# Segment sums on one Trainium2 core: running sums copied into PSUM ahead of the matmuls and back

## The chip, the cores and the metric

One core of a Trainium2 chip runs the whole program in one launch. The metric is device time in microseconds (us). The matrix engine is called PE below, the vector engine DVE, the scalar engine ACT, GpSimd POOL, and the queue of plain loads and stores SP.

## What is computed

A graph network step on 1250 nodes of 512 features and 20000 edges sorted by destination. First a mixture of four two-layer convolutions with a residual and a layer norm gives `x_mid`; the change leaves this part alone. Then comes the message step, which it touches:

```
x1 = x_mid[src].reshape(-1, 16, 32);  x2 = edge_attr.reshape(-1, 16, 32)
contrib = coeff[p] * x1[:, i1[p]] * x2[:, i2[p]]            # 64 paths p
edge_out[:, i3[p]] += contrib
out[dst] += edge_out                                        # segment sum over edges
result = layernorm(x_mid + out)
```

## The kernel before

The message step is `messages_block`. It turns the sum round: for each of the 64 paths it sums the bare products x1*x2 over the edges of a node into SUM (1250 nodes in 10 windows of 128 rows, 64 paths of 32 columns), and only at the end multiplies by the coefficient and adds into the output segment (`combine`).

The edges are cut into 160 tiles of 125, eight tiles to a group, 20 groups. The 64 paths are cut into 4 chunks of 16 paths (512 columns). So there are 80 chunks, numbered k = 4g + c for group g and path chunk c, and every engine goes through them in this order:

- POOL (`gather`, line 654) gathers a group's rows of `x_mid` with eight indirect DMAs into one half of X1; SP loads the edge rows into X2.
- DVE (`products`, line 724) writes the chunk's products into PR, which has two halves, one per chunk in turn: 16 multiplications, line 744. Before it may overwrite a half, PE must be done with the chunk two before.
- ACT (`onehot`, line 785) builds for each group and each window that it touches a one-hot matrix S (node of each edge): eight Square instructions (line 790) and one Relu (line 794).
- PE (`window`, line 871) sums. Because edges are sorted, a group touches one or two windows here (three or more are allowed for). For each chunk and window PE first clears a PSUM bank with a bf16 matmul of zeros (line 876), then adds one fp32 matmul per tile that touches the window (line 882; each shows as two instructions of 512 columns, each with its weight load), then closes with a one-column matmul (line 883) that raises `sums_ps`. Tests on flag bits skip the tiles that do not touch the window.
- DVE (`add_sums`, line 704) adds each finished bank to SUM (line 713), for chunk k-2 just before the products of chunk k; so the products wait behind this addition. Ahead of chunk 2, DVE also waits there for the clearing of SUM, which POOL finishes last (line 670; the wait is line 737).

After the last products SP fetches the `x_mid` rows for the residual over X1 (line 644), and DVE runs `combine` (line 763, 128 instructions) with the additions of the last two chunks between, then `normalize`.

Of the kernel before, what the change touches and what calls it, by code (L numbers as in the profile page):

```python
# [14 lines left out]
P = 128  # L15
# [8 lines left out]
EP = 125  # L24
# [537 lines left out]
def messages_block(nc, dram, keep):  # L562

    ctx = ExitStack()
    with ctx:
# [12 lines left out]
        SQ = sb("SQ", [P, G, P], BF16)  # L578
        IDX = sb("IDX", [P, 2, G], I32)
        bits = sb("bits", [1, NG, NT + 1], I32)  # L580
# [20 lines left out]
        idx_ready, waited_p, waited_v, waited_a = sem("idx_ready"), sem("waited_p"), sem("waited_v"), sem("waited_a")  # L601
# [4 lines left out]
        squares, squares_read, first_ready, second_ready, extra_ready = sem("squares"), sem("squares_read"), sem("first_ready"), sem("second_ready"), sem("extra_ready")  # L606

        sums_ps, sums_read = sem("sums_ps"), sem("sums_read")
# [5 lines left out]
        PAIRS = NT * NG * NC  # L614

# [60 lines left out]
        def _(dve):  # L676
            step = Chain(dve, chain_v)

            for credit in (sums_read, sums_ps):
                dve.sem_inc(credit, 2)  # L680
# [7 lines left out]
            nc.vector.memset(bits[:, :, :], 0)  # L688
# [4 lines left out]
            step(nc.vector.tensor_reduce(packed, spread, AX.X, ALU.add))  # L693
            step(nc.vector.tensor_copy(bits[:, :, 0:NT].rearrange("p g w -> p w g"), packed))
# [4 lines left out]
            pairs = dve.alloc_register("pairs_v")  # L699
            span = [dve.alloc_register(f"span_v{i}") for i in range(2)]  # L700
            dve.reg_mov(pairs, 0)
            windows_of(dve, span, 0)

            def add_sums(c):

                lo, hi = bounds(dve, span)
                with dve.Fori(lo, hi) as w:
                    at = dve.snap(pairs, min_val=0, max_val=PAIRS)

                    dve.wait_ge(sums_ps, at + 3)
                    acc = SUM[:, bass.ds(w, 1), c * CW:(c + 1) * CW]
                    nc.vector.tensor_tensor(acc, acc, ps[:, bass.ds((w % 2) * NC + c, 1), :], ALU.add).then_inc(sums_read, 1)  # L713
                    dve.reg_add(pairs, pairs, 1)

# [8 lines left out]
            def products(g, half, turn):  # L724
                if half == 0:
                    paths[0] = load_paths(0)
                for c in range(NC):
                    off = paths[0]

                    if c < 2 and half == 0:
                        with dve.If(turn > 0):
                            add_sums(c + 2)
                    else:
                        if c == 2 and half == 0:
                            with dve.If(turn < 1):
                                dve.wait_ge(sum_zeroed, 3)
                                dve.sem_inc(waited_v, 1)
                        add_sums((c + 2) % NC)
                    if c == 0:  # L740
                        dve.wait_ge(x1_loaded[half], turn * (16 * G) + 16 * G)
                        dve.wait_ge(x2_loaded[half], turn * 16 + 16)
                    for j in range(PC):
                        ins = nc.vector.tensor_tensor(PR[0:EP, c % 2, :, j * EXT:(j + 1) * EXT], X1[0:EP, half, :, bass.ds(off[j], EXT)], X2[half][0:EP, :, bass.ds(off[PC + j], EXT)], ALU.mult)  # L744
                    ins.then_inc(products_ready, 1)

                    if (half, c) != (1, NC - 1):
                        paths[0] = load_paths((c + 1) % NC)
                    if c == 1:
                        windows_of(dve, span, g)  # L750

            groups(dve, products)

# [24 lines left out]
        def _(act):  # L778
            made, before, done, ahead_g = (act.alloc_register(name) for name in ("made_a", "pairs_before", "pairs_done", "ahead_g"))
            span = [act.alloc_register(f"span_a{i}") for i in range(2)]  # L780
            ahead = [act.alloc_register(f"ahead_a{i}") for i in range(2)]
            act.reg_mov(made, 0)
            act.reg_mov(before, 0)

            def onehot(g, w, slot, which, ready):

                at = act.snap(made, min_val=0, max_val=PAIRS)
                for j in range(G):
                    ins = nc.scalar.activation(SQ[0:EP, j, :], iota_w[0:EP, bass.ds(w * P, P)], ACT.Square, bias=negdst[0:EP, bass.ds(g * G + j, 1)])  # L790
                ins.then_inc(squares, 1)
                act.wait_ge(squares, at + 1)
                act.sem_inc(waited_a, 1)
                nc.scalar.activation(S[0:EP, slot, which, :, :], SQ[0:EP, :, :], ACT.Relu, bias=1.0, scale=-1.0).then_inc(ready, 1)

                act.drain().then_inc(squares_read, 1)
                act.wait_ge(squares_read, at + 1)
                act.reg_add(made, made, 1)

            def group_onehots(g, slot):  # L800

                windows_of(act, ahead, g)
                lo, hi = bounds(act, ahead)
                onehot(g, lo, slot, 0, first_ready)
                with act.If(hi - lo > 1):
                    act.reg_add(done, ahead[0], 1)
                    onehot(g, act.snap(done, min_val=1, max_val=NT - 1), slot, 1, second_ready)
# [8 lines left out]
            act.sem_inc(waited_a, 1)  # L816
            group_onehots(0, 0)

            def group(g, half, turn):
                windows_of(act, span, g)  # L820
                lo, hi = bounds(act, span)
                for c in range(NC):

                    act.wait_ge(products_ready, (g + 2) * NC + c + 1)
                    act.wait_ge(sums_ps, act.snap(before, min_val=0, max_val=PAIRS) + 2)
                    act.sem_inc(waited_a, 1)
                    if c == 0 and half == 0:
                        group_onehots(g + 1, 1)
                    if c == 0 and half == 1:  # L830
                        with act.If(turn < NG // 2 - 1):
                            act.reg_add(ahead_g, turn * 2, 2)
                            group_onehots(act.snap(ahead_g, True, min_val=2, max_val=NG - 2), 0)
                            act.sem_inc(waited_a, 1)
                    with act.If(hi - lo > 2):

                        with act.Fori(lo + 1, hi) as w:
                            act.reg_add(before, before, 1)
                            act.wait_ge(sums_ps, act.snap(before, min_val=0, max_val=PAIRS) + 2)
                            act.sem_inc(waited_a, 1)  # L840
                            onehot(g, w, half, 1, extra_ready)
                        act.sem_inc(waited_a, 1)
                    with act.If(hi - lo < 3):
                        with act.If(hi - lo > 1):
                            act.reg_add(before, before, 1)
                        act.reg_add(before, before, 0)
                    act.reg_add(before, before, 1)

            groups(act, group)

# [123 lines left out]
```

## Time and profile before

| | us |
|---|---|
| three runs | 1718.02 to 1719.98, median 1719.12 |
| the profiled execution, its own time | 1717.0 |
| its span, first to last instruction | 1715.1 |
| message step in it, from its first products to the end | 1028.4 to 1715.1 |
| PE busy over the span | 1590.3 (93%) |
| DVE busy | 864.1 (50%) |
| POOL busy | 353.8 (21%) |
| ACT busy | 225.1 (13%) |

The times below are counted from the start of the span. In the rows, "x16" is a run of 16 like instructions shown as one, the first number is the start, the second how long the run lasted, and what stands in square brackets is the idle time of that engine just before, with what ended it. The ends of matmuls are modelled: a row of one matmul contains a tail that the next one overlaps, so distances between starts are used.

### The profile page before, as it was taken

To read this page: it belongs to the slowest core of one execution; us is meant where nothing else is said; L and a number is where in the kernel's file an instruction comes from. 1 tells how busy PE (TensorE), PEld (TensorE's weight loads), DVE (VectorE), ACT (ScalarE), POOL (GpSimd) and SP (SyncE) were. 2 spreads that over 40 slices of the span, in tenths; PEclk is the share of its full clock that TensorE was granted. 3 is DMA by queue.
4 is the path that set the end of the run, shared out by engine and by line. 5 is a ranking of instruction groups with operands and counts; after the bars stand their busy time and mean duration, and the time that the engine had idled before them with its cause. 6 is when DMAs were issued, how large, how long until landed. Compare 5 with 4: busy or idle time off the path is not lost. (4 is left out here: it accounts for less than half of the span.)

```text
span 1715.1 us, 24746 instructions
## 1 busy us (share of the span) xinstructions
PE 1590.3 (93%) x6724; PEld 896.9 (52%) x6725; DVE 864.1 (50%) x2285; ACT 225.1 (13%) x465; POOL 353.8 (21%) x233
## 2 busy tenths in 40 slices
PE   7999999999999999999999927999999999999960
PEld 6988755565466545565466503444444444444420
DVE  7988512101111112101111236888888888888778
ACT  2011001011001111011001120102011221211100
POOL 0000000001001100001001156536354543533200
PEclk8999999999999999999999968999999999999985
DMA  2000101001010011001020033445444453543401
GB/s 65 0 0 0 57 1 56 1 1 57 0 56 1 1 56 55 1 1 57 0 104 1 25 101 103 146 133 157 125 149 135 130 147 108 150 132 106 141 13 60
DMA packets 71995, 112.93 MB, mean 66 GB/s; under 512 B 26955, under 2 KB 27206, under 8 KB 71882
## 3 DMA queue, kind: packets, MB, share of 16 engines
q1 hardware_dynamic: 36042, 70.40, 12.1%
q0 software_dynamic: 35840, 41.15, 8.7%
q8 instruction: 55, 0.90, 0.2%
q14 instruction: 58, 0.48, 0.1%
HBM read 106.18 MB, written 5.18 MB: 65 GB/s over the span
## 5 line engine op out<-in xcount | busy, mean ns | idle before, releaser
L882 PE MATMUL psb<-PR,S 125*128 125x512 f32 x1352 | 603.5, 595 | 1.1 <-issue 0.9
L882 PEld LDWEIGHTS psb<-PR,S 125*128 125x128 f32 x1352 | 255.1, 190 | 276.3 <-issue 273.5
L399 DVE TENSOR_TENSOR BIASED<-ps,BB 128x512 f32<-128x512 f32 x80 | 55.4, 692 | 493.3 <-PE ps L539 493.3
L662 POOL DMA_INDIRECT X<-x_mid,IDX x160 | 287.3, 1796 | 61.0 <-issue 43.7
L206 POOL TENSOR_TENSOR X<-X,GATED 128x512 f32<-128x512 f32 x40 | 50.8, 1270 | 944.4 <-ACT GATED L248 944.4
L744 DVE TENSOR_TENSOR PR<-X 125x256 f32 x640 | 218.2, 422 | 0.0
L744 DVE TENSOR_TENSOR PR<-X,shared_kept 125x256 f32 x640 | 217.9, 423 | 0.0
L491 PE MATMUL ps<-AT,HH 128*128 128x512 f32 (+1 forms) x600 | 208.5, 362 | 5.6 <-DVE large L367 2.9
L491 PE MATMUL ps<-AT,HL 128*128 128x512 f32 (+1 forms) x600 | 204.8, 355 | 0.0
L528 PE MATMUL ps<-W,shared_kept 128*128 128x512 f32 x320 | 140.7, 592 | 0.9 <-DVE shared_kept L378 0.9
L528 PE MATMUL ps<-W,AG 128*128 128x512 f32 x320 | 141.2, 594 | 0.0
L539 PE MATMUL ps<-W,H1T 128*128 128x512 f32 x320 | 140.6, 592 | 0.0
L539 PE MATMUL ps<-W,XT 128*128 128x512 f32 x320 | 140.6, 592 | 0.0
L713 DVE TENSOR_TENSOR SUM<-SUM,psb x116 | 79.8, 688 | 115.9 <-PE psb L883 101.9
L790 ACT ACTIVATE SQ<-shared_kept,dstF_kept 125x128 bf16 x232 | 70.9, 388 | 486.4 <-issue 434.0
L491 PEld LDWEIGHTS ps<-AT,HH 128*128 128x128 f32 x600 | 114.0, 190 | 24.1 <-issue 8.5
L491 PEld LDWEIGHTS ps<-AT,HL 128*128 128x128 f32 x600 | 114.0, 190 | 17.5 <-issue 1.9
L469 PE MATMUL ps<-H1T,W 125*128 125x128 bf16 x1960 | 122.6, 220 | 0.0
L469 PEld LDWEIGHTS ps<-H1T,W 125*128 125x128 bf16 x1960 | 119.2, 98 | 2.1 <-issue 0.4
L361 DVE TENSOR_SCALAR W<-W,srcF 125x1280 bf16<-125x1280 f16 x196 | 108.3, 552 | 16.7 <-PE ps L470 16.3
L417 DVE TENSOR_TENSOR AG<-ps,INV 128x512 f32<-128x512 f32 (+1 forms) x48 | 28.9, 603 | 158.6 <-PE ps L491 158.6
L528 PEld LDWEIGHTS ps<-W,shared_kept 128*128 128x128 f32 x320 | 60.7, 190 | 77.1 <-issue 77.1
(130 smaller groups left out, 902.9 us busy)
## 6 DMA issues: line engine op xcount, KB each, us to landing
shared_kept<-in_edge_attr SPq DMA_DIRECT2D x10, 2000.0 KB
X<-in_edge_attr SPq DMA_DIRECT2D x10, 2000.0 KB
W<-in_Wl SPq DMA_DIRECT2D x8, 1024.0 KB, 5.1
W<-in_Wr SPq DMA_DIRECT2D x8, 1024.0 KB, 5.4
X<-x_mid,IDX POOLq DMA_INDIRECT x160, 7.0
X<-in_x SPq DMA_DIRECT2D x2, 1024.0 KB, 8.9
BB<-in_bl SPq DMA_DIRECT2D x8, 256.0 KB, 5.9
x_mid<-XT SPq DMA_DIRECT2D x2, 1024.0 KB, 4.2
```

What stands on the lines that cost most here:

```text
L206: nc.gpsimd.tensor_tensor(X[:, t, :], X[:, t, :], GATED[:, t % 2, :], ALU.add).then_inc(y_added, 1)
L361: nc.vector.tensor_scalar(ohs[0:EP, j, :], iota16[0:EP, :], srcF[:, bass.ds(b * BLK + j, 1)], None, ALU.is_equal)
L399: nc.vector.tensor_tensor(BIASED[:, t % 2, :], ps[:, t % 2, :], BB[:, l, :], ALU.add).then_inc(dense_read, 1)
L469: nc.tensor.matmul(ps[:, half * 4 + s // 4, (s % 4) * P:(s % 4 + 1) * P], ohs[0:EP, j, s * P:(s + 1) * P], ohd[0:EP, j, :], start=False, s ...
L491: mm = nc.tensor.matmul(ps[:, bank, 0:nt * P], part[:, s, k * P:(k + 1) * P].bitcast(dt), counts[:, s, t0 * P:(t0 + nt) * P], start=(s == ...
L528: mm = nc.tensor.matmul(ps[:, u, :], agg[:, k, (a + u) * P:(a + u + 1) * P], WL[:, k, :], start=(k == 0), stop=False)
L539: mm = nc.tensor.matmul(ps[:, u, :], own[:, k, (a + u) * P:(a + u + 1) * P], WR[:, k, :], start=False, stop=(k == KT - 1))
L662: nc.gpsimd.indirect_dma_start(out=X1[0:EP, half, j, :], out_offset=None, in_=dram["x_mid"], in_offset=bass.IndirectOffsetOnAxis(ap=IDX[0: ...
L713: nc.vector.tensor_tensor(acc, acc, ps[:, bass.ds((w % 2) * NC + c, 1), :], ALU.add).then_inc(sums_read, 1)
L744: ins = nc.vector.tensor_tensor(PR[0:EP, c % 2, :, j * EXT:(j + 1) * EXT], X1[0:EP, half, :, bass.ds(off[j], EXT)], X2[half][0:EP, :, bass ...
L790: ins = nc.scalar.activation(SQ[0:EP, j, :], iota_w[0:EP, bass.ds(w * P, P)], ACT.Square, bias=negdst[0:EP, bass.ds(g * G + j, 1)])
L882: nc.tensor.matmul(bank, onehot, PR[0:EP, c % 2, j, :], start=False, stop=True, skip_group_check=True)
```

## The change

PSUM banks now carry the running sum itself. ACT copies the SUM columns of the coming chunk into a bank (`seed`), PE adds the tiles' matmuls on top, and ACT copies the bank back into SUM (`store`). The first window of a group always uses banks 0 to 3, the second banks 4 to 7. PE clears all eight banks once at the start and no more; PE's line 876 and DVE's `add_sums` are gone. PE takes the second window first and goes through the tiles from the upper half down; only the first window's close raises `chunk_done`, which DVE and ACT wait for. ACT builds one-hots in two halves of four tiles, since SQ is half as large.

```
-                nc.tensor.matmul(bank, zero16[0:EP, :], zrow16[0:EP, :], start=True, stop=True)
-                for tiles in (range(0, G // 2), range(G // 2, G)):
+                for tiles in (range(G // 2, G), range(G // 2 - 1, -1, -1)):
...
                 for c in range(NC):
                     pe.wait_ge(first_ready, g + 1)
+                    pe.wait_ge(seeded, g * NC + c + 1)
                     pe.wait_ge(products_ready, (g + 2) * NC + c + 1)
-                    window(g, c, lo, half, 0, flags[half][0])
+                    pe.sem_inc(waited_t, 1)
                     with pe.If(hi - lo > 1):
                         with pe.If(hi - lo < 3):
...
+                            window(g, c, other_bank[:, c, :], half, 1, flags[half][1])
...
+                    window(g, c, first_bank[:, c, :], half, 0, flags[half][0]).then_inc(chunk_done, 1)
...
+            for b in range(2 * NC):
+                last = nc.tensor.matmul(ps[:, b, :], zero16[0:EP, :], zrow16[0:EP, :], start=True, stop=True)
+            last.then_inc(cleared, 1)
```

On DVE:

```
-                    if c < 2 and half == 0:
-                        with dve.If(turn > 0):
-                            add_sums(c + 2)
-                    else:
-                        if c == 2 and half == 0:
-                            with dve.If(turn < 1):
-                                dve.wait_ge(sum_zeroed, 3)
-                                dve.sem_inc(waited_v, 1)
-                        add_sums((c + 2) % NC)
+                    dve.wait_ge(chunk_done, g * NC + c + 1)
+                    dve.sem_inc(waited_v, 1)
...
-            combine(0, 0, PC // 2)
-            add_sums(2)
-            combine(0, PC // 2, PC)
-            combine(1, 0, PC)
-            add_sums(3)
-            combine(2, 0, PC)
-            combine(3, 0, PC)
+            for c in range(NC):
+
+                dve.wait_ge(stored, (NG - 1) * NC + c + 1)
+                combine(c, 0, PC)
```

On ACT (`group`: at chunk k it stores chunk k-1 and seeds the same columns for the next group; at c = 0 it also builds the next group's one-hots; the wait for the cleared SUM now stands here):

```
+            def store(k, c, slot):
...
+                act.wait_ge(chunk_done, k + 3)
...
+                        nc.scalar.copy(columns(second_of(span[slot]), c), other_bank[:, c, :])
...
+                nc.scalar.copy(columns(lo, c), first_bank[:, c, :]).then_inc(stored, 1)
+                act.wait_ge(stored, k + 1)
...
+            def seed(c, slot):
...
+                        nc.scalar.copy(other_bank[:, c, :], columns(second_of(span[slot]), c))
...
+                nc.scalar.copy(first_bank[:, c, :], columns(lo, c)).then_inc(seeded, 1)
...
+                    else:
+                        act.wait_ge(sum_zeroed, 3)
+                        act.sem_inc(waited_a, 1)
+                        with act.If(turn > 0):
+                            store(g * NC - 1, NC - 1, 1)
+                            seed(NC - 1, 0)
```

`seeded` and `chunk_done` start with credits of 4 and 2, so the first group needs no seed and the first two chunks no predecessor.

```order
L892 ISA [waits first_ready]
L874 ISA [waits products_ready]
L876 MATMUL psb<-shared_kept 128x512
L878 REGISTER_ALU
L878 COMPARE_AND_BRANCH
L880 REGISTER_ALU
L880 COMPARE_AND_BRANCH
L882 MATMUL psb<-PR,S 128x512
```

and the same place in the changed kernel:

```order
L917 ISA [waits first_ready]
L918 ISA [waits seeded]
L920 REGISTER_ALU [waits products_ready]
L920 COMPARE_AND_BRANCH
L921 COMPARE_AND_BRANCH
L906 COMPARE_AND_BRANCH
L908 REGISTER_ALU
L908 COMPARE_AND_BRANCH
L910 MATMUL psb<-PR,S 128x512
```

The clearing matmul that came straight after the wait is gone; the tests on the number of windows now stand ahead of the first tile's matmul.

DVE's instructions ahead of a chunk's products (group 0, chunk 1), before the change:

```order
L732 COMPARE_AND_BRANCH
L621 ISA
L708 UNCONDITIONAL_BRANCH
L708 ISA
L713 ISA [waits sums_ps]
L713 ISA
L713 TENSOR_TENSOR SUM<-SUM,psb 128x512
L714 ISA
L708 COMPARE_AND_BRANCH
L732 UNCONDITIONAL_BRANCH
L744 ISA
L744 TENSOR_TENSOR PR<-X,shared_kept 125x8x32
```

and in the changed kernel, from the end of the products of the chunk before:

```order
L724 ISA
L724 TENSOR_TENSOR PR<-X,shared_kept 125x8x32
L706 TENSOR_LOAD path_kept
L718 REGISTER_ALU
L724 ISA [waits chunk_done]
L724 TENSOR_TENSOR PR<-X,shared_kept 125x8x32
```

The loop with the addition is gone, and the first multiplication itself waits for PE.

## Rows read from the trace of the kernel before

**Rows 1.** Stretches of the message step; PEclk is the granted clock.

```profile
core 0: us, PE busy (x) PEld busy (x) DVE busy (x) ACT busy (x) POOL busy (x), PEclk, DMA share, GB/s
...
1058.70:1062.00 3.30, 3.30 (x5) 1.37 (x6) 3.30 (x10) 0.00 (x0) 0.00 (x0) 0.50 0.01 2
...
1075.00:1103.00 28.00, 28.00 (x72) 12.52 (x71) 24.22 (x68) 3.50 (x9) 12.18 (x8) 1.00 0.41 125
1254.00:1300.00 46.00, 46.00 (x118) 20.37 (x117) 39.01 (x111) 8.05 (x19) 18.81 (x12) 1.00 0.43 133
```

**Rows 2.** PE's groups of instructions: the clearing matmuls.

```profile
L876 PE MATMUL psb<-shared_kept 125*128 125x512 bf16 x116 | 44.1, 380 | 46.9 <-DVE PR L744 46.4 <-issue 0.5
```

**Rows 3.** Timeline of PE, two chunks of one window.

```profile
1082.36 7.03 PE L882 MATMUL psb<-PR,S 125*128 125x512 f32 x16
1089.22 0.17 PE L883 MATMUL psb<-shared_kept 125*128 125x1 bf16 x1
1089.25 0.38 PE L876 MATMUL psb<-shared_kept 125*128 125x512 bf16 x1
1089.47 7.03 PE L882 MATMUL psb<-PR,S 125*128 125x512 f32 x16
```

**Rows 4.** Timeline of PE, gate logits: fp32 weight loads, 4 moving columns each.

```profile
17.88 0.94 PE L450 MATMUL ps<-GW,XT 128*128 128x4 f32 x7 [0.46 <-ACT XT L215]
...
20.36 1.15 PE L450 MATMUL ps<-GW,XT 128*128 128x4 f32 x9
```

**Rows 5.** Groups of PE's weight loads (PEld).

```profile
L882 PEld LDWEIGHTS psb<-PR,S 125*128 125x128 f32 x1352 | 255.1, 190 | 276.3 <-issue 273.5
```

**Rows 6.** Timeline, start of the message step: PE, POOL and DVE.

```profile
1043.57 0.17 PE L883 MATMUL psb<-shared_kept 125*128 125x1 bf16 x1
...
1050.67 0.17 PE L883 MATMUL psb<-shared_kept 125*128 125x1 bf16 x1
1058.69 0.61 PE L876 MATMUL psb<-shared_kept 125*128 125x512 bf16 x1 [7.85 <-DVE PR L744]
1059.18 8.81 PE L882 MATMUL psb<-PR,S 125*128 125x512 f32 x16
...
1075.18 7.10 PE L882 MATMUL psb<-PR,S 125*128 125x512 f32 x16
...
1044.81 6.95 POOL L670 MEMSET SUM<- 128x8192 f32 x1
...
1052.48 0.69 DVE L713 TENSOR_TENSOR SUM<-SUM,psb  x1 [13.29 <-POOL SUM L670]
```

**Rows 7.** Timeline, DVE and a weight load around the chunks of rows 3.

```profile
1089.73 0.69 DVE L713 TENSOR_TENSOR SUM<-SUM,psb  x1 [1.08 <-PE psb L883]
1090.33 5.45 DVE L744 TENSOR_TENSOR PR<-X 125x256 f32 x16
...
1096.47 0.30 PEld L882 LDWEIGHTS psb<-PR,S 125*128 125x128 f32 x2
```

**Rows 8.** Timeline of POOL: one gather beside products, the next alone.

```profile
1031.85 8.42 POOL L662 DMA_INDIRECT X<-x_mid,IDX  x1 [0.30 <-issue]
1040.58 1.21 POOL L662 DMA_INDIRECT X<-x_mid,IDX  x1 [0.31 <-issue]
```

**Rows 9.** Timeline of ACT: the one-hots of one window.

```profile
1221.51 2.45 ACT L790 ACTIVATE SQ<-shared_kept,dstF_kept 125x128 bf16 x8 [23.61 <-PE psb L883]
1224.08 1.06 ACT L794 ACTIVATE S<-SQ 125x1024 f32<-125x1024 bf16 x1
```

**Rows 10.** ACT's groups: copies of 512 columns out of PSUM.

```profile
L257 ACT COPY H1T<-ps 128x512 f32<-128x512 f32 x40 | 23.0, 584 | 188.4 <-PE ps L515 188.4
```

**Rows 11.** Timeline, last group: PE's two windows of chunk 78, DVE's last products.

```profile
1642.13 1.88 PE L882 MATMUL psb<-PR,S 125*128 125x512 f32 x4
...
1644.09 6.17 PE L882 MATMUL psb<-PR,S 125*128 125x512 f32 x14
...
1642.39 0.69 DVE L713 TENSOR_TENSOR SUM<-SUM,psb  x1 [1.58 <-PE psb L883]
1642.99 5.45 DVE L744 TENSOR_TENSOR PR<-X 125x256 f32 x16
```

**Rows 12.** DVE's groups from 1645 us to the end.

```profile
L763 DVE SCALAR_TENSOR_TENSOR X<-SUM,coef_kept,X 128x160 f32 x128 | 38.4, 380 | 7.5 <-DMA X<-x_mid 4.1 <-DVE X L763 1.9 <-issue 1.4
...
L713 DVE TENSOR_TENSOR SUM<-SUM,psb x4 | 2.8, 688 | 0.6 <-DVE X L763 0.6
```

**Rows 13.** Timeline of DVE: `combine` of a whole chunk, after a load of 16 offsets.

```profile
1665.48 9.56 DVE L763 SCALAR_TENSOR_TENSOR X<-SUM,coef_kept,X 128x160 f32 x32 [0.97 <-DVE X L763]
```

More of the change, by code:

```diff
@@ L698, in _ @@
             nc.vector.memset(SUM[:, 1:ZV, :], 0.0).then_inc(sum_zeroed, 1)
[L699 to L714, printed above, removed]
             def load_paths(c):
@@ L778, in _ @@
         def _(act):
-            made, before, done, ahead_g = (act.alloc_register(name) for name in ("made_a", "pairs_before", "pairs_done", "ahead_g"))
-            span = [act.alloc_register(f"span_a{i}") for i in range(2)]
-            ahead = [act.alloc_register(f"ahead_a{i}") for i in range(2)]
+            made, extras, ahead_g, other = (act.alloc_register(name) for name in ("made_a", "extras_a", "ahead_g", "other_a"))
+            span = [[act.alloc_register(f"span_a{h}_{i}") for i in range(2)] for h in range(2)]
@@ L782, in _ @@
             act.reg_mov(made, 0)
[L783 to L798, printed above, removed]
+            for r in [extras] + span[1]:
+                act.reg_mov(r, 0)
@@ new lines, in second_of, with onehot @@
+            def second_of(span):
+                act.reg_add(other, span[0], 1)
+                return act.snap(other, min_val=1, max_val=NT - 1)
+            def onehot(g, w, slot, which):
+                for part in range(2):
+                    at = act.snap(made, min_val=0, max_val=2 * PAIRS)
+                    tiles = slice(part * (G // 2), (part + 1) * (G // 2))
+                    for j in range(G // 2):
+                        ins = nc.scalar.activation(SQ[0:EP, j, :], iota_w[0:EP, bass.ds(w * P, P)], ACT.Square, bias=negdst[0:EP, bass.ds(g * G + tiles.start + j, 1)])
+                    ins.then_inc(squares, 1)
+                    act.wait_ge(squares, at + 1)
+                    act.sem_inc(waited_a, 1)
+                    last = nc.scalar.activation(S[0:EP, slot, which, tiles, :], SQ[0:EP, :, :], ACT.Relu, bias=1.0, scale=-1.0)
+                    last.then_inc(squares_read, 1)
+                    act.wait_ge(squares_read, at + 1)
+                    act.sem_inc(waited_a, 1)
+                    act.reg_add(made, made, 1)
@@ L800, in group_onehots @@
             def group_onehots(g, slot):
-                windows_of(act, ahead, g)
-                lo, hi = bounds(act, ahead)
-                onehot(g, lo, slot, 0, first_ready)
+                lo, hi = bounds(act, span[slot])
                 with act.If(hi - lo > 1):
-                    act.reg_add(done, ahead[0], 1)
-                    onehot(g, act.snap(done, min_val=1, max_val=NT - 1), slot, 1, second_ready)
+                    with act.If(hi - lo < 3):
+                        onehot(g, second_of(span[slot]), slot, 1)
+                    act.reg_add(made, made, 0)
@@ L849, in _ @@
+                    extra_windows(g, c, half)
             groups(act, group)
+            store(NG * NC - 1, NC - 1, 1)
             for i, (t0, nt) in enumerate(SPANS):
```

120 lines of the change are left out of this document (71 added, 49 removed).

## The prediction

> **What bounds the kernel now.** I read the views in this order: busy time by stretch, PE's groups, the timeline of two neighbouring chunks, then the two ends of the message step.
>
> In the message step PE is the bound: over two stretches it is busy 28.00 of 28.00 and 46.00 of 46.00 us at the full 2.4 GHz, DVE 24.22 and 39.01 [rows 1]. Inside it, one chunk of one window lasts from 1082.36 to 1089.47, 7.11 us: 6.86 from the first tile's matmul to the closing one, 0.25 from the close over the clear to the next tile's matmul [rows 3]. There are 116 clears [rows 2] in 80 chunks, so 36 chunks (nine groups) have two windows, the last group among them [rows 11], and 44 have one.
>
> Two places are not bound by PE. At the start PE stops for 7.85 us after chunk 1, because DVE, before the products of chunk 2, waits 13.29 us for POOL's clearing of SUM [rows 6]; PE then starts again at half clock, 0.50 or 1.2 GHz [rows 1]. At the end, from the last products on, DVE is the path: 128 `combine` instructions of 38.4 us and four additions of 2.8 us [rows 12].
>
> **The change part by part.** The sum is made against the profiled execution's own 1717.0 us (span 1715.1); the median of the runs, 1719.12, lies 2.1 above it.
>
> *Start.* DVE no longer waits for POOL there; products of chunk 2 need only chunk 0, closed at 1043.57 [rows 6]. They would run from some 1044.1 to 1049.6, before PE closes chunk 1 at 1050.67. So PE goes on without the stop and at full clock. Before, chunk 4's first tile stood at 1075.18. Now, chunks 2 and 3 follow the close at 1050.67 with 0.11 + 6.86 = 6.97 us each (the 0.11 is the next term), so chunk 4 starts near 1050.67 + 2 x 6.97 + 0.11 = 1064.7: **10.5 us** gained. The wait moves to ACT, ahead of the next group's one-hots, its first store and seed. POOL ends at 1044.81 + 6.95 = 1051.8; one-hots cost 2.45 + 1.06 us [rows 9], in two halves with one more handover, say 4.5; a store and a seed 0.58 each [rows 10] with a wait between. That is done by about 1059, and PE wants it at 1064.7: 5 us in hand.
>
> *Clears.* From chunk 4 to chunk 77, whose close starts the last products, there are 116 - 4 - 4 = 108 windows. Each loses the 0.25 us from close to first tile, but not for nothing: the clear also covered the first tile's fp32 weight load. The one-column close is too short to do so. What an uncovered load costs shows where the moving side has 4 columns: nine instructions last 1.15 us, seven 0.94 [rows 4], so 0.105 us each; with the column work 0.11. I take it as the price: 0.25 - 0.11 = 0.14 per window, **14.8 us** (0.137 unrounded). The bounds: the load's whole row, 0.190 [rows 5], gives 0.06 per window, 6.5 us; no exposure (0.03, as for the bf16 load of the clear in rows 3) gives 0.22, 23.8 us. I choose 0.11 because those rows are the only ones where such loads follow short matmuls at full clock.
>
> *Whether DVE keeps up.* Before, from a close (1089.22) DVE's addition starts 0.51 later, the products another 0.60 later and last 5.45 [rows 7]; the first tile's weights are loaded at 1096.47, 0.69 after the products end. Without the addition the round is 0.51 + 5.45 + 0.69 = 6.65 us, against PE's new 6.97. PE's sequencer loses the clear from the path between wait and first tile but gains the tests on the number of windows, at most three more instructions; at about 0.12 each (four sequencer steps within the 0.69) that leaves the round at or under 7.0. So it fits, barely. New waits queue nothing else: behind PE's wait for the seed stand only its own tiles.
>
> *ACT.* Per group of two windows two one-hots (9 us), 8 stores and 8 seeds of 0.58 (9.4 us) and some 0.3 us for each wait on its own store: about 22 us, while PE needs 4 x 7.95 = 31.8. A seed is wanted three chunks, over 20 us, after the store it follows. I cost it at nothing; the cover is those three chunks. POOL's gathers and SP's loads are triggered by the products as before, and earlier.
>
> *The order of windows and tiles.* PE's idle "issue" time at clears is 0.5 us in all [rows 2]; I book zero for skipping tiles in another order (bounds: 1.5 gained, 2 lost).
>
> *End.* The last products start straight after chunk 77's close instead of after its addition: 0.6 us [rows 11]. The four additions (2.8) and the idle time before them (0.6) go; five loads of offsets become four. The gaps before `combine` instructions without the DMA's 4.1 are 3.4 [rows 12]; three gaps of 0.97 [rows 13] and a longer first load come in their place, 3.2. **4.2 us** in all. `combine` of chunks 78 and 79 waits for ACT's stores, which follow PE's end (1658.5 before, some 25 us earlier now) by a microsecond, long before DVE gets there.
>
> Sum: 10.5 + 14.8 + 4.2 = 29.5, so 1717.0 - 29.5 = 1687.5 in the profiled execution and 1719.1 - 29.5 = 1689.6 at the median, which is my forecast: 1689.6.
>
> **The rivals.**
>
> *The load is hidden all the same.* Weight loads run beside matmuls everywhere in this trace; if the next tile's load slips ahead of the close, each window gains 0.22, in all 9.0 more: 1680.6. Against it: the clear's own small load was not ahead either, it begins with the close. The Trainium skill ("TensorE: Matmul & The Clock Gate", Step-by-step: what each phase is for) says that PE's queue pulls the next load ahead of running matmuls when it goes to the background buffer; by that rule, with the buffer free, the time is this rival's. Here the close itself holds weights of its own. Chance 0.12.
>
> *The load is exposed whole, or DVE's round binds.* At 0.06 a window the sum is 8.3 less, 1697.9. If the round stays at 7.11 us, the 40 one-window chunks from 4 to 77 gain nothing, 5.5 less: 1695.1. For it: 6.65 to 7.0 against 6.97 is close. Chance 0.18 together.
>
> *POOL's clearing of SUM collides with DVE's products.* Before, it ran while DVE stood still. Now products of chunks 2 and 3 run beside it. One of POOL's indirect DMAs took 8.42 us beside products, 1.21 alone [rows 8], so the two do hinder each other. If the clearing (6.95) and the products exclude one another, DVE is 5 to 7 us late once, and PE may fall to half clock (8.81 against 7.10 us a chunk): 5 to 8.5 us of the first term go, 1694.6 to 1698.1. The Trainium skill ("SBUF — State Buffer", Who interferes with whom) holds that a DVE instruction with two SBUF inputs hinders only GpSimd instructions that read SBUF, and a clearing only writes; by that the forecast stands. No row shows the pair together. Chance 0.15.
>
> *ACT becomes the bound: slower.* Everything rests on ACT's 22 us a group of two windows. Its copies into PSUM and its jumps over skipped code are in no row. It decides from 31.8 us on; at 36 us, if each of the 16 copies cost 0.9 more, nine groups lose 9 x 4.2 = 38 us, more than the gain: 1689.6 + 38 = 1728, slower than before. Against it: copies out of PSUM take 0.58 [rows 10]. Chance 0.04.
>
> *The change does nothing*, because something else paces the chunks: the full PE rows speak against it. Chance 0.02.
>
> **How the numbers follow.** The forecast, 1689.6, has the rest, 0.49. Two of these at once push to 1706 or to 1679. The range leaves out ACT as bound, no effect and the coincidences of two: 1680 to 1699. About 0.2% (3.4 us) is what a measurement of this kernel can tell from no change. All cases but the last two are faster by more: 0.94; within it 0.02; slower 0.04.
>
> **What would show it.** Right: PE without a gap from chunk 0's start to the last close at full clock; 7.0 us between first tiles of one-window chunks; 0.11 us between close and first tile; DVE's products ending before PE wants them; no DVE wait for POOL; ACT busy well under PE's time and never named as what PE waits for. Wrong: gaps on PE ended by ACT's seeds; POOL's clearing much longer than 7 us or DVE's products of chunk 2 or 3 longer than 5.45; a period that stays at 7.1.

## The result and the profile after

| | before | after |
|---|---|---|
| median of four runs, us | 1719.55 | 1689.71 (1689.32 to 1689.96) |
| ratio, 95% interval | | 0.9827 (0.981 to 0.9844) |
| span of the profiled execution | 1715.1 | 1687.9 |

The forecast was 1689.6. The medians moved by 29.84 us, the profiled executions by 27.2 in span. A match to 0.1 us is luck: the median of the kernel before was 0.43 higher in these runs than the 1719.12 that the forecast started from, and the terms below don't match that well. Four stretches of the two traces can be laid beside each other, cut at the same events:

| stretch | before | after | gained | forecast |
|---|---|---|---|---|
| span's start to first products of the message step | 1028.43 | 1030.07 | -1.64 | 0 |
| first products to chunk 4's first tile | 46.75 | 36.79 | 9.96 | 10.5 |
| from there to the close of chunk 77 | 566.71 | 551.44 | 15.27 | 14.8 |
| from there to the end of `combine` | 55.82 | 52.13 | 3.69 | 4.2 |

The first row is work that the change doesn't touch. One group of gate matmuls there, 80 of line 450, took 13.92 us in the trace of before and 15.53 in this one (timeline of PE, the changed kernel):

```profile
18.27 15.53 PE L450 MATMUL ps<-GW,XT 128*128 128x4 f32 x80 [0.46 <-ACT XT L215]
```

In the traces of the experiments below it takes from 14.06 to 16.54, whatever was changed; the mean granted clock of this stretch is 0.63 where it took 13.92 and 0.52 where it took 16.54. So it belongs to the execution. The three touched stretches together gained 28.92 us against 29.5.

The page of the changed kernel, busy time of each engine and its share of the span, then the chain that ended last, by engine:

```profile
PE 1576.7 (93%) x6606; PEld 888.3 (53%) x6617; DVE 793.2 (47%) x2169; ACT 361.8 (21%) x722; POOL 340.6 (20%) x233
...
PE 34%; DVE 3%; issue 2%; DVEq 1%; DMA 0%; ACT 0%
```

DVE lost 71 us of work and ACT gained 137; PE's share is the same as before. The stretches that answer to [rows 1], and one stretch from ACT's one-hots in one two-window group to those in the next (columns as there):

```profile
1058.70:1062.00 3.30, 3.30 (x10) 1.50 (x9) 1.87 (x6) 2.12 (x4) 2.07 (x3) 1.00 0.27 63
...
1254.00:1300.00 46.00, 45.98 (x113) 20.16 (x112) 36.68 (x109) 19.19 (x42) 25.47 (x17) 1.00 0.47 140
...
1482.11:1516.27 34.16, 34.00 (x86) 14.76 (x85) 24.02 (x71) 16.34 (x36) 15.21 (x11) 1.00 0.49 138
```

Where PE stood at half clock before (0.50, 1.2 GHz) it is at 1.00, 2.4 GHz. ACT is busy for half of that last stretch, 16.34 of 34.16 us. The start of the message step, answering to [rows 6] and [rows 3], timeline by engine:

```profile
1045.64 0.17 PE L911 MATMUL psb<-shared_kept 125*128 125x1 bf16 x1
1045.66 7.11 PE L910 MATMUL psb<-PR,S 125*128 125x512 f32 x16
1052.62 0.17 PE L911 MATMUL psb<-shared_kept 125*128 125x1 bf16 x1
1052.64 7.11 PE L910 MATMUL psb<-PR,S 125*128 125x512 f32 x16
...
1066.57 0.17 PE L911 MATMUL psb<-shared_kept 125*128 125x1 bf16 x1
1066.86 7.13 PE L910 MATMUL psb<-PR,S 125*128 125x512 f32 x16
...
1043.41 6.97 POOL L673 MEMSET SUM<- 128x8192 f32 x1
...
1046.07 5.46 DVE L724 TENSOR_TENSOR PR<-X,shared_kept 125x256 f32 x16 [5.25 <-PE psb L911]
1053.04 5.45 DVE L724 TENSOR_TENSOR PR<-X,shared_kept 125x256 f32 x16 [1.52 <-PE psb L911]
...
1051.80 1.28 ACT L770 ACTIVATE SQ<-shared_kept,dstF_kept 125x128 bf16 x4 [22.63 <-issue]
...
1058.47 0.59 ACT L828 COPY psb<-SUM 128x512 f32 x1 [0.46 <-ACT SUM L816]
```

The reader is to see four things. PE goes on after chunk 1 without the stop of 7.85 us. From close to close it is 6.98 us (1045.64, 1052.62) where it was 7.11. POOL's clearing of SUM (1043.41 to 1050.38) lies beside DVE's products of chunk 2 (1046.07 to 1051.53), and neither is longer than alone: 6.97 against 6.95 before, 5.46 against 5.45. And the seed for chunk 4 is done at 1059.06, 7.8 us before PE begins it. The 0.11 us between close and next tile can't be read off these rows as such: the first tile's row starts 0.02 after the close, and the rest lies inside it, since from its start to the next close it is 6.96 us where it was 6.86. The distance from close to close is the measure.

The weight loads at two closes (timeline of PEld; the closes stand at 1259.56 and 1266.54, the second one ends a group):

```profile
1259.57 0.30 PEld L910 LDWEIGHTS psb<-PR,S 125*128 125x128 f32 x2 [0.33 <-issue]
...
1266.72 0.30 PEld L910 LDWEIGHTS psb<-PR,S 125*128 125x128 f32 x2 [0.51 <-issue]
```

Two loads of 0.190 alone would be 0.38; the row of two has 0.30, so the first one shows only 0.11 before the second begins. It starts with the close or later, in this trace never ahead of it. ACT's copies by group (busy us, mean ns of one, idle before), and what DVE and PE waited for from 1000 to 1690:

```profile
L816 ACT COPY SUM<-psb 128x512 f32 x80 | 47.0, 588 | 137.6 <-PE psb L911 84.9 <-issue 52.7
L828 ACT COPY psb<-SUM 128x512 f32 x76 | 44.6, 587 | 21.7 <-ACT SUM L816 21.7
...
L826 ACT COPY psb<-SUM 128x512 f32 x36 | 21.2, 590 | 20.4 <-ACT SUM L816 20.4
L814 ACT COPY SUM<-psb 128x512 f32 x36 | 21.1, 585 | 142.7 <-PE psb L911 112.0 <-issue 30.7
```

```profile
DVE PR L724 <- PE psb L911: 157.9, 78, 5.2
...
PE psb L910 <- issue: 17.6, 1, 17.6
```

In this view PE waits once, before its first tile, and never for ACT; DVE waits for PE ahead of 78 chunks, 2 us on average. A copy into PSUM takes as long as one out of it (587 and 588 ns, [rows 10] 584). At the end, DVE's timeline and the group of `combine`, answering to [rows 12, 13]:

```profile
1618.73 5.45 DVE L724 TENSOR_TENSOR PR<-X 125x256 f32 x16 [2.50 <-PE psb L911]
1628.97 9.56 DVE L740 SCALAR_TENSOR_TENSOR X<-SUM,coef_kept,X 128x160 f32 x32 [4.79 <-issue]
```

```profile
L740 DVE SCALAR_TENSOR_TENSOR X<-SUM,coef_kept,X 128x160 f32 x128 | 38.4, 380 | 7.8 <-issue 4.8 <-DVE X L740 2.9
```

### The profile page after: what moved, and what is told of

Same layout as the page of the kernel before. It is cut to its first block and busy times, and to the rows that moved or that the text cites. A ratio compares the mean times of both kernels' runs of the same rounds, so it can differ in the third digit from the quotient of the medians.

```text
span 1687.9 us, 24805 instructions
## 1 busy us (share of the span) xinstructions
PE 1576.7 (93%) x6606; PEld 888.3 (53%) x6617; DVE 793.2 (47%) x2169; ACT 361.8 (21%) x722; POOL 340.6 (20%) x233
## 5 line engine op out<-in xcount | busy, mean ns | idle before, releaser
L910 PE MATMUL psb<-PR,S 125*128 125x512 f32 x1352 | 597.2, 601 | 18.1 <-issue 17.6
L910 PEld LDWEIGHTS psb<-PR,S 125*128 125x128 f32 x1352 | 248.9, 191 | 327.8 <-issue 327.8
L665 POOL DMA_INDIRECT X<-x_mid,IDX x160 | 274.0, 1713 | 61.0 <-issue 43.7
L539 PEld LDWEIGHTS ps<-W,XT 128*128 128x128 f32 x320 | 60.9, 190 | 76.4 <-issue 76.2
L539 PEld LDWEIGHTS ps<-W,H1T 128*128 128x128 f32 x320 | 60.9, 190 | 76.4 <-issue 76.4
```

The costliest lines, as they stand in the source:

```text
L539: mm = nc.tensor.matmul(ps[:, u, :], own[:, k, (a + u) * P:(a + u + 1) * P], WR[:, k, :], start=False, stop=(k == KT - 1))
L665: nc.gpsimd.indirect_dma_start(out=X1[0:EP, half, j, :], out_offset=None, in_=dram["x_mid"], in_offset=bass.IndirectOffsetOnAxis(ap=IDX[0: ...
L910: nc.tensor.matmul(bank, onehot, PR[0:EP, c % 2, j, :], start=False, stop=True, skip_group_check=True)
```

## The experiments

Times are medians; ratios are to the kernel before on the same chip, with 95% intervals. Unless it is said otherwise, the edit is made to the changed kernel.

**The start alone.** The kernel before, with POOL's clearing of SUM ahead of its gather of group 1:

```
-            gather(1, 1)
             nc.gpsimd.memset(SUM[:, ZA:NT, :], 0.0).then_inc(sum_zeroed, 1)
+            gather(1, 1)
```

> The kernel before, with POOL's clearing of SUM moved ahead of its gather of group 1; nothing else changes, the clears and the additions stay. The start term by itself: DVE's wait for the cleared SUM ends some 14 us earlier, so PE's stop of 7.85 us and the half clock after it (1.7 us in one chunk, a little in the next) go. Theory A: 9.5 to 10 us less than the kernel before, about 1709 of 1719; the gather that now comes later is wanted only by chunk 4, far behind. Theory B (POOL's gather of group 1, later now, makes chunk 4 late, or the clearing collides with the products of chunk 1): 0 to 4 us less, 1715 to 1719.

1708.49 us, ratio 0.9948 (0.9931 to 0.9964). Timeline, POOL and PE:

```profile
1023.76 6.92 POOL L669 MEMSET SUM<- 128x8192 f32 x1
...
1066.65 7.07 PE L882 MATMUL psb<-PR,S 125*128 125x512 f32 x16
```

From the first products (1030.26) to chunk 4's first tile it is 36.39 us, 10.36 less than before; later stretches keep their length (chunk 4's first tile to the last close 583.06, before 583.12). So a third of the gain has nothing to do with PSUM: it is one wait, and two exchanged lines in the old kernel give it.

**The wait put back into the changed kernel.**

```
                     dve.sem_inc(waited_v, 1)
+                    if c == 2 and half == 0:
+                        with dve.If(turn < 1):
+                            dve.wait_ge(sum_zeroed, 3)
+                            dve.sem_inc(waited_v, 1)
```

> The changed kernel with DVE's wait for the cleared SUM put back ahead of the products of chunk 2, nothing else. Theory A (at the start only that wait held PE): PE stands still again after chunk 1 until POOL's clearing (to about 1050.4) plus 0.7 plus products of 5.45, some 5 us this time since the additions no longer stand before the products, and falls to 1.2 GHz or not: 4 to 8 us, so 1694 to 1698. Theory D (the start's gain came from the eight clears done early or from the first addition leaving DVE): under 1 us, 1690.

1696.87 us (1691.39 to 1700.25), 0.9871 (0.9841 to 0.9902). Timeline of PE and DVE:

```profile
1060.09 9.02 PE L914 MATMUL psb<-PR,S 125*128 125x512 f32 x16 [7.61 <-DVE PR L728]
...
1053.72 10.82 DVE L728 TENSOR_TENSOR PR<-X,shared_kept 125x256 f32 x32 [12.83 <-POOL SUM L673]
```

The stop and the slow chunk after it (9.02 instead of 7.11) are back; chunk 4 begins at 1076.07, 9.2 us later than in the changed kernel. This is the same term from the other side. The stop is longer than the 5 us expected because POOL's clearing ends at 1053.47 here, not at 1050.38: one gather beside products, ahead of it on POOL, took 8.41 us where it took 5.07 in the trace of the changed kernel. It took 8.42 in the kernel before [rows 8], so the size of the start term hangs on this gather too. The four runs spread over 9 us, so the median says less than the trace.

**The clears put back.** A matmul of zeros, 512 columns, ahead of each window's tiles; it adds zeros to the bank, DVE's additions stay away:

```
                 here = pe.snap(flags, min_val=0, max_val=2 ** G - 1)
+                nc.tensor.matmul(bank, zero16[0:EP, :], zrow16[0:EP, :], start=False, stop=True, skip_group_check=True)
```

> The changed kernel with one bf16 matmul of zeros, 512 columns, put back ahead of every window's tiles; it adds zeros on top of the seed, so nothing else moves. Theory A (PE's own train sets the pace, and of each clear's 0.25 us only 0.14 was saved, because the first tile's fp32 weight load is uncovered in its place): one-window chunks go from 6.98 back to 7.11 us, 0.14 us for each of 108 windows, 15 us, so 1704.8 us. Theory B (the round between DVE and PE sets the pace and taking the additions off DVE gave the gain): 1690, period still 6.98.

1701.56 us, 0.9911 (0.9891 to 0.9931), 11.9 more than the changed kernel. Timeline of PE:

```profile
1052.69 0.17 PE L912 MATMUL psb<-shared_kept 125*128 125x1 bf16 x1
1052.72 0.38 PE L905 MATMUL psb<-shared_kept 125*128 125x512 bf16 x1
1052.94 7.03 PE L911 MATMUL psb<-PR,S 125*128 125x512 f32 x16
```

The distance from close to close is 7.11 again (1052.69 to 1059.80), so 0.13 a window belongs to the clear. Two more things show. With the clears back, the stretch from chunk 4's first tile to the close of chunk 77 is still 3.58 us shorter than before (563.13 against 566.71): something else was gained there. And 107 clears lie in this stretch, at 0.13 each 13.9 us, not the 11.7 by which it is longer than in the changed kernel: something is lost there when the clears go.

Both can be counted. Take the middle value of the distances from close to close in chunks that don't begin a group (one window: 7.11 before and here, 6.98 in the changed kernel; two windows: 8.21 and 7.95), and add up by how much all chunks from 5 to 77 exceed it: 3.5 us before, 2.1 in the changed kernel, nothing (0.03) here. What was gained is the subject of the next experiment, what was lost that of the one on the late first chunk.

**The order of the tiles.** The first of the two: the old order, lower half first, in the changed kernel.

```
-                for tiles in (range(G // 2, G), range(G // 2 - 1, -1, -1)):
+                for tiles in (range(0, G // 2), range(G // 2, G)):
```

> The changed kernel, with the tiles of a window taken in the old order, from the lowest half up. What is computed is the same. In the kernel before, some two-window groups had chunks longer than their matmuls (7.03 where 6.25 is the work, 8.16 where 7.11 is), and these stalls are gone in the changed kernel, about 3.6 us in all. Theory A (the order of the tiles did it: the tests that skip tiles come where PE's queue is empty): a part of 3.6 comes back, 1692 to 1693. Theory B (the order of the windows, or DVE's additions that stood between, did it): no change, 1690. The timed difference is at the edge of what can be told; the lengths of the chunks of two-window groups in the profile decide.

1693.05 us, 0.9854 (0.9831 to 0.9877); from the close of chunk 3 to that of chunk 77 it is 554.96 us against 551.73, 3.2 more. Timeline of PE at the start of a two-window group, first in this kernel, then in the changed one:

```profile
1208.67 0.17 PE L911 MATMUL psb<-shared_kept 125*128 125x1 bf16 x1
1209.88 4.55 PE L910 MATMUL psb<-PR,S 125*128 125x512 f32 x10 [1.04 <-issue]
```

```profile
1206.73 0.17 PE L911 MATMUL psb<-shared_kept 125*128 125x1 bf16 x1
1206.85 4.55 PE L910 MATMUL psb<-PR,S 125*128 125x512 f32 x10
```

DVE's products for these chunks end at 1207.79 and 1205.86: the first tile follows 2.09 us later with the old order, 0.99 with the new. PE's sequencer steps through the tests of the tiles that are skipped before it reaches the first one that counts, and the second window's tiles are the upper ones: in the slower trace tests of lines 906 and 908 follow one another from 1208.46 to 1209.82, and the first tile's weight load begins at 1209.87. So in the changed kernel the order of the tiles is worth 3.2 us.

The kernel before had stops of the same kind, partly in other groups: three groups' first chunks, and one more chunk of the third group, lost 3.4 of the 3.5 us. Between closes it is 1.98 and 7.03 us instead of 1.96 and 6.25 in groups 9 and 11, and 1.44 and 8.16 instead of 1.10 and 7.11 in group 18. Timeline of PE, the kernel before, first chunk of group 9:

```profile
1308.99 0.17 PE L883 MATMUL psb<-shared_kept 125*128 125x1 bf16 x1
1309.06 0.39 PE L876 MATMUL psb<-shared_kept 125*128 125x512 bf16 x1
1309.92 6.27 PE L882 MATMUL psb<-PR,S 125*128 125x512 f32 x14 [0.47 <-issue]
```

No wait stands between the clear and the tile; tests of lines 878 and 880 fill the time from 1309.08 to 1309.86. The changed kernel keeps a smaller stop of this kind, 0.75 us in all, in groups 12 and 16, whose second window has one tile; group 12, chunk 48:

```profile
1386.36 1.12 PE L910 MATMUL psb<-PR,S 125*128 125x512 f32 x2
1387.32 0.17 PE L911 MATMUL psb<-shared_kept 125*128 125x1 bf16 x1
1387.61 7.13 PE L910 MATMUL psb<-PR,S 125*128 125x512 f32 x16
```

What removed the old stops isn't shown: the order of the tiles, that of the windows, and DVE's products, which end earlier before a chunk's turn since the additions are gone, were not tried one by one in the kernel with clears.

**The uncovered load.** A close of 256 columns instead of one, adding zeros:

```
-                return nc.tensor.matmul(bank[:, 0:1], zero16[0:EP, :], zrow16[0:EP, 0:1], start=False, stop=True, skip_group_check=True)
+                return nc.tensor.matmul(bank[:, 0:256], zero16[0:EP, :], zrow16[0:EP, 0:256], start=False, stop=True, skip_group_check=True)
```

> The changed kernel with the closing matmul of each window 256 columns wide instead of 1, still adding zeros: 0.107 us more work at 2.4 GHz. Theory A (between close and next tile PE waits for the fp32 weight load of about 0.107 us): the wider close only fills that wait, period 6.98, 1689.7 us within 2. Theory C (the 0.11 us after a close is a fixed cost of closing, the load is hidden): 0.107 more for each of 108 windows, 11.5 us, 1701, period 7.08.

1690.63 us, 0.9845 (0.9825 to 0.9864). Timeline of PE:

```profile
1052.52 0.27 PE L911 MATMUL psb<-shared_kept 125*128 125x256 bf16 x1
1052.63 7.03 PE L910 MATMUL psb<-PR,S 125*128 125x512 f32 x16
1059.50 0.27 PE L911 MATMUL psb<-shared_kept 125*128 125x256 bf16 x1
```

255 more columns cost nothing in such a chunk: still 6.98 us from close to close, and 0.11 from close to next tile. That time was idle on the matmul side, spent on a load. (First chunks come a little later here, and the run is 0.9 us above the changed kernel.)

**No close at all.** The second window has none; the first ends with tile 0 itself, always summed, which raises `chunk_done`:

```
-                    window(g, c, first_bank[:, c, :], half, 0, flags[half][0]).then_inc(chunk_done, 1)
+                    window(g, c, first_bank[:, c, :], half, 0, flags[half][0], 'tile').then_inc(chunk_done, 1)
...
+                if close == 'tile':
+                    return nc.tensor.matmul(bank, S[0:EP, half, which, 0, :], PR[0:EP, c % 2, 0, :], start=False, stop=True, skip_group_check=True)
```

> The changed kernel without closing matmuls: the second window gets none (nobody waits for it alone), and the first window ends with the matmul of tile 0, run without a test (the lowest tile always touches the first window), which raises the semaphore. Theory A: each of 108 windows loses close and uncovered load, 0.135 us; two-window chunks lose 0.27, so 9.2 us for 34 of them. One-window chunks would go from 6.98 to 6.84, as far as the round between DVE and PE lets them: 0 to 5.6 us for 40. So 1675 to 1680.5. Theory B (the round sets the pace): one-window chunks stay at 6.98 and even two-window ones gain little: 1685 or more.

1681.28 us (1680.17 to 1683.2), 0.9791 (0.977 to 0.9812): 8.4 less than the changed kernel, just short of what Theory A expected. Timeline of PE (L913 is tile 0):

```profile
1101.46 6.17 PE L911 MATMUL psb<-PR,S 125*128 125x512 f32 x14
1107.47 1.02 PE L913 MATMUL psb<-PR,S 125*128 125x512 f32 x2
1108.33 6.22 PE L911 MATMUL psb<-PR,S 125*128 125x512 f32 x14
```

6.87 us a chunk (1101.46 to 1108.33). The 0.11 is gone: the next chunk's load now runs beside tile 0's 512 columns. It shows besides that the round of DVE and PE closes in 6.87 us at most, in chunks that don't begin a group.

**The late first chunk.** The second of the two open things. In the changed kernel the first chunk of a one-window group takes 6.98 to 7.26 us from close to close; DVE there waits for PE and only then for the two loads. On top of the kernel without closes, the order of the waits exchanged:

```
-                    dve.wait_ge(chunk_done, g * NC + c + 1)
-                    dve.sem_inc(waited_v, 1)
                     if c == 0:
                         dve.wait_ge(x1_loaded[half], turn * (16 * G) + 16 * G)
                         dve.wait_ge(x2_loaded[half], turn * 16 + 16)
+                    dve.wait_ge(chunk_done, g * NC + c + 1)
+                    dve.sem_inc(waited_v, 1)
```

> The kernel without closing matmuls (the first window ends with tile 0 itself, which is then always summed, and the second window has no close), in which DVE also waits for the two loads of the next group before it waits for PE, not after. What is computed is the same. In the kernel without closes alone the chunks after a group's first took 6.87 to 6.91 us and the first chunk 7.0 to 7.2, because the products start later behind the two waits on loads. Theory A (those two instructions after the close make the first chunk late): first chunks fall to about 6.9, 20 x 0.1 to 0.2 = 2 to 4 us less, 1677 to 1680. Theory B (the lateness comes from the loads' semaphores or the register loads of offsets themselves): no change, 1681.

1680.61 us (1678.08 to 1681.54), 0.9783 (0.9767 to 0.98), not to be told from the kernel without closes by its times. In the traces, the first tiles of the first four new groups follow those of the chunk before by 7.10, 6.94, 6.94 and 6.96 us where it was 7.14, 7.27, 6.99 and 7.11, and from the first to the last products it is 1.7 us less. So the two waits are part of the lateness, a smaller part than expected. DVE's share is gone: in all new groups but one (group 5, 1.34) the first products begin 0.86 us after the second matmul of tile 0, like the others, where it was 0.95 or 1.07. What is left lies between the end of the products and PE's first tile, and stays open.

**DVE given its time back.** Eight of a chunk's 16 products cut in two, which costs DVE about as much as the additions did (products of 6.00 us instead of 5.45):

```
                     for j in range(PC):
-                        ins = nc.vector.tensor_tensor(PR[0:EP, c % 2, :, j * EXT:(j + 1) * EXT], X1[0:EP, half, :, bass.ds(off[j], EXT)], X2[half][0:EP, :, bass.ds(off[PC + j], EXT)], ALU.mult)
+                        for tiles in (slice(0, G // 2), slice(G // 2, G)) if j < 8 else (slice(0, G),):
+                            ins = nc.vector.tensor_tensor(PR[0:EP, c % 2, tiles, j * EXT:(j + 1) * EXT], X1[0:EP, half, tiles, bass.ds(off[j], EXT)], X2[half][0:EP, tiles, bass.ds(off[PC + j], EXT)], ALU.mult)
```

> The changed kernel, with 8 of the 16 product instructions of a chunk cut into two of four tiles each; what is computed is the same. It gives back to DVE about as much time as the additions took: 8 more fixed parts of an instruction, estimated at 0.07 us each, so products of about 6.0 us instead of 5.45. Theory A: in one-window chunks DVE's round (close to products 0.43, products, products to PE's first weight load 0.76) and PE's 6.98 lie close together, so the removed clears pay there only because the additions left DVE too. Then the round becomes about 7.23 us, one-window chunks go from 6.98 to about 7.2, first chunks of a group to about 7.7: 30 x 0.25 plus 10 x 0.6 = 13 us more, about 1703. Theory B: PE has slack left in the round, DVE's extra time is hidden, 1690.

1742.73 us, 1.0129 (1.0102 to 1.0156): slower than the kernel before, and far from either theory. Timeline of PE, POOL and DVE:

```profile
1101.06 9.66 PE L911 MATMUL psb<-PR,S 125*128 125x512 f32 x16 [3.84 <-issue]
...
1126.76 5.78 POOL L665 DMA_INDIRECT X<-x_mid,IDX  x1 [0.30 <-issue]
...
1134.41 5.01 POOL L665 DMA_INDIRECT X<-x_mid,IDX  x1 [0.30 <-issue]
...
1094.04 11.98 DVE L725 TENSOR_TENSOR PR<-X,shared_kept 125x128 f32 x48 [5.01 <-issue]
```

Two things happened. One-window chunks that don't begin a group take 6.98 us or 7.02 to 7.46, mostly in turn, 7.17 on average: that is near theory A's 7.23, and costs 6 us. This suggests that with the additions' time still on DVE one-window chunks would have gained nothing, so that some 5 of the 13.9 us of the clears need both parts of the change. The larger part was not foreseen: the gathers. The eight indirect DMAs of a group take 15.8 us on POOL on average in the changed kernel (15.3 from 1116.00 to 1131.32) and 21.8 here (24.9 from 1125.23 to 1150.17), because those that start beside products take up to 5.9 us, whereas many in the changed kernel get through in 1.4. From issue until rows land it is 7.8 us (median). The last gather of group 2 leaves POOL at 1086.02, and DVE, which has stood for 5 us, begins that group's products 8.0 us later, at 1094.04. PE stops nine times for 27.4 us in all, and restarts below full clock (granted 0.50 from 1101.06 to 1103.50; 9.66 us for a chunk of 7.11). As a test of DVE's slack the total is spoiled by this; as a warning it is the most useful of the runs. Why cut products hold the gather up more than whole ones isn't shown.

**ACT made slower.** Each copy of 512 columns in pieces, four of 128 and, in a second kernel, eight of 64:

```
-                nc.scalar.copy(columns(lo, c), first_bank[:, c, :]).then_inc(stored, 1)
+                for q in range(0, CW, 128):
+                    ins = nc.scalar.copy(columns(lo, c)[:, q:q + 128], first_bank[:, c, q:q + 128])
+                ins.then_inc(stored, 1)
```

> The changed kernel, with each of ACT's copies of 512 columns (store and seed) in four copies of 128 columns. What is computed is the same. Theory A, a seed is wanted three chunks after the store: ACT's work of a two-window group grows from about 21.5 to about 26 us of the 31.8 that PE needs, hidden, 1690 as before (up to 3 more at the start, where the first seeds stand behind the clearing). Theory B, each store or seed is on the path of its chunk: 0.9 us or so more on each of 80 chunks, 1740 to 1760.

1688.91 us, 0.9832 (0.9812 to 0.9853): nothing lost.

> The changed kernel, with each of ACT's copies of 512 columns in eight copies of 64 columns. What is computed is the same. Where ACT begins to decide: estimated at 33 to 38 us of ACT in a two-window group against the 31.8 of PE, and 21 to 25 in a one-window group against 28. Theory A (ACT's sum over a group, not one copy's length, decides): two-window groups become 1 to 6 us longer each, PE's waits name ACT's seeds, 1700 to 1745. If ACT's lag of a two-window group can be made up in the one-window groups that follow (three chunks of slack, 20 us), much less: 1690 to 1700. Theory B, that ACT has no part in the pace at all: 1690.

1696.57 us, 0.9877 (0.9861 to 0.9894), 6.9 more. Timeline of ACT and PE:

```profile
1604.89 1.23 ACT L835 COPY psb<-SUM 128x64 f32 x8
...
1607.27 7.82 PE L918 MATMUL psb<-PR,S 125*128 125x512 f32 x14 [4.04 <-issue]
```

In the two-window groups ACT now works without a rest, 31.8 us from the first store behind one group's one-hots (1472.13) to that of the next (1503.95), just PE's time. Of the last six groups five have two windows, and ACT has no time to catch up. The seeds for the first chunks of groups 15 and 16 already come after the products and hold PE for 0.1 and 0.6 us; at group 19's first chunk the seed is late (done at 1606.12, the products at 1601.10): one stop of 4 us, and 14 matmuls in 7.82 instead of 6.25 us. This is the point from which ACT decides, and it is where the prediction had put it, at 31.8 us a group.

## Why the prediction was right, point by point

*Start*: 9.96 against 10.5. The mechanism is shown from both sides, 10.36 alone and 9.2 when put back. The missing 0.5: chunk 1 closes 22.55 us after the first products instead of 22.24, and chunk 4's first tile comes 14.24 after that close, booked as 14.05, since chunk 4's first tile begins 0.29 after a close and not 0.11.

*Clears*: booked 0.137 a window, measured 0.13 (7.108 to 6.978 us, the mean of the undisturbed one-window chunks), and for 107 windows, not 108: the sum books chunk 4's own clear here and once more in the start term. So 13.9 instead of 14.8. The choice of 0.11 us for the uncovered load, from [rows 4], is confirmed by the 256-column close, which is free, and by the kernel without closes, which gains it back. The rival of the hidden load fell: the load starts with the close (1259.57), not ahead of it. The Trainium skill's rule ("TensorE: Matmul & The Clock Gate", Step-by-step: what each phase is for) has loads pulled ahead of running matmuls when they go to the background buffer. The trace agrees in so far as this load runs beside the close, and without closes beside tile 0; none is ahead of the close. Whether the close's own weights held the buffer until then isn't shown.

*The order of windows and tiles*: the step that was wrong. "I book zero", bounds 1.5 gained and 2 lost. By the excess over the undisturbed distances, the kernel before lost 3.5 us, 3.4 of it to stops at skipped tiles, and the changed kernel loses 0.75 to them. The tile order alone is worth 3.2 us in the changed kernel, beyond both bounds. I had looked only at the idle time ahead of the clearing matmuls [rows 2] and at two chunks of one window [rows 3]. The stops stood in three groups of two windows, most of their time between a clear and its first tile.

*Whether DVE keeps up*: right in chunks that don't begin a group, wrong in first chunks, chiefly those of groups 2, 4, 6 and so on. DVE, chunk 32, with the close of chunk 30 at 1259.56 and chunk 32's first load at 1266.72:

```profile
1260.21 5.46 DVE L724 TENSOR_TENSOR PR<-X,shared_kept 125x256 f32 x16 [1.73 <-PE psb L911]
```

The products start 0.65 us after the close instead of 0.43, PE's first load follows 1.06 after them, and with 5.45 that makes 7.16, over the 6.98; in groups 3, 5 and so on DVE starts after 0.53, and little or nothing is lost. "It fits, barely" was read off a chunk that is not a first one. All the excess behind chunk 4's start sums to 2.1 us in the changed kernel: 0.75 for the stops named above, the rest nearly all late first chunks. So 13.9 + 3.5 - 2.1 = 15.3, and the trace has 15.27. Against the 14.8 booked, the clears gave 0.9 less, the vanished stops 2.8 more and the late first chunks 1.3 less: the errors of the sum cancelled here by luck, and the total looks better than its terms.

*End*: 3.69 against 4.2. The last products start 0.44 from the close, 0.67 less than before, where 0.6 was booked. The additions and the idle time ahead of them went (3.4), as booked. But idle time ahead of `combine` is 7.8 us in all, where 4.1 and 3.2 were booked.

*The rivals*: POOL's clearing didn't collide with the products; by the Trainium skill's rule ("SBUF — State Buffer", Who interferes with whom) a clearing, which reads nothing, isn't hindered, and the trace agrees: 6.97 us. ACT has 16.34 us of work in 34.16 and its copies in four pieces, 188 us in all instead of 134, still changed nothing. DVE as the bound stays the nearest: first chunks show it already, and with DVE's time given back the others do too.

The remaining 0.9 us between 28.92 and the 29.84 of the medians has the size by which executions differ (the gate matmuls of line 450 alone vary by 2.6).

## What to carry over

A running sum can stay in the matrix engine's accumulator banks, seeded and drained by an idle engine, if the seed is wanted several steps after the store; then the length of a copy doesn't matter, only the engine's sum over a whole group. When a small covering instruction goes, look for what it covered: half of the clear's 0.25 us came back as a weight load that nothing hides, and ending on a real tile instead of a one-column close was worth a further 8.4 us. Read the first chunk of a group as well as a middle one before saying that a round fits.

## What was not expected of the hardware

- Eight copies of 64 columns, one behind the other, take 1.23 us into PSUM and about 1.05 out of it, against 0.59 for one of 512: a copy cut in eight takes about twice as long.
- Cutting half of the products in two raised the time of a group's gathers beside them from 15.8 to 21.8 us on average, while a clearing by the same engine took 6.97 us beside products and 6.95 without.
- From the clear to the first tile's matmul PE took 0.86 us in one chunk of the kernel before and 0.22 in most; tests of skipped tiles lay between, and no wait.
- 80 small matmuls of the untouched part took 13.92 to 16.54 us in different executions, at a mean granted clock of 0.63 to 0.52.
